# LSTM step: turns and bias in 32-column tiles, x parts and bias of the next group at two places of the step

**Trace summary.** The page is one execution under the profiler, slowest core; times in us unless marked ns, Lnnn a source line. Parts: engine busy times, 40 slices in busy tenths (PEclk is TensorE's granted clock), DMA queues, the critical chain, the costliest instruction groups (busy, mean ns, idle before and its releaser), DMA issues.

```text
span 1658.8 us, 100650 instructions; the slowest of 8 cores (1617.3 to 1658.8 us)
## 1 busy us (share of the span) xinstructions
PE 1500.9 (90%) x46164; PEld 1151.0 (69%) x46164; DVE 635.4 (38%) x2783; ACT 690.0 (42%) x3750; POOL 66.7 (4%) x172
## 2 busy tenths in 40 slices
PE   8963999989999999999999999999899999999998
PEld 3341666667777777777777777777777777777777
DVE  1253457523333333333333333333333333333333
ACT  2242447734444444444444444444344444444444
POOL 2031111100000000000000000000000000000000
PEclk9965559979999999999999999999999999999999
DMA  9106133000000000000000000000000000000000
GB/s 229 42 29 169 25 51 51 2 2 5 6 5 6 5 6 5 6 5 6 5 6 5 6 5 6 5 6 5 6 5 6 5 6 5 6 5 6 5 6 6
DMA packets 15779, 31.90 MB, mean 19 GB/s; under 512 B 2444, under 2 KB 10780, under 8 KB 15100
## 3 DMA queue, kind: packets, MB, share of 16 engines
q1 hardware_dynamic: 15356, 25.46, 7.1%
HBM read 19.36 MB, written 6.09 MB: 15 GB/s over the span
## 4 chain that ended last, share of the span: by engine, by line
issue 73%; PE 5%; POOL 1%; DVE 0%; ACT 0%; POOLq 0%; DVEq 0%
PE g_ig L898 1%; PE g_lf L911 1%; PE g_lf L898 1%; POOL ob L854 1%; PE g_o L898 0%; PE cr L963 0%; PE g_lf L905 0%; PE fill L861 0%; PE g_ig L872 0%; PE g_o L911 0%; PE g_lf L872 0%; PE g_o L872 0%; PE g_ig L865 0%; PE cr L920 0%; ACT tig L979 0%
## 5 line engine op out<-in xcount | busy, mean ns | idle before, releaser
L898 PE MATMUL g_ig<-wh,hs 128*16 128x128 f32 (+3 forms) x7920 | 332.7, 274 | 17.7 <-issue 17.0
L1002 DVE TENSOR_SCALAR sel<-kc,behind 128x8 f32<-128x8 f32 x495 | 114.6, 231 | 451.4 <-ACT over L975 451.4
L898 PE MATMUL g_o<-wh,hs 128*16 128x64 f32 (+3 forms) x7920 | 230.7, 220 | 25.1 <-issue 24.6
L975 ACT ACTIVATE over<-g_lf 128x4 f32<-128x4 f32 x495 | 85.8, 173 | 370.9 <-PE g_lf L898 370.9
L898 PE MATMUL g_lf<-wh,hs 128*16 128x68 f32 (+3 forms) x7920 | 228.2, 227 | 8.2 <-issue 7.4
L898 PEld LDWEIGHTS g_ig<-wh,hs 128*16 128x16 f32 (+3 forms) x7920 | 206.6, 100 | 32.6 <-issue 32.2
L898 PEld LDWEIGHTS g_o<-wh,hs 128*16 128x16 f32 (+3 forms) x7920 | 186.0, 100 | 35.1 <-issue 34.8
L986 ACT ACTIVATE tc<-g_lf 128x4 f32<-128x4 f32 x496 | 86.4, 174 | 293.8 <-PE g_lf L911 293.6
L1020 DVE SCALAR_TENSOR_TENSOR hs<-g_o,tc 128x4 f32<-128x4 f32 x496 | 80.6, 163 | 267.6 <-ACT tc L986 258.1
L979 ACT ACTIVATE tig<-g_ig 128x128 f32<-128x128 f32 x496 | 138.1, 278 | 73.4 <-PE g_ig L898 39.6
L963 PE MATMUL cr<-c,sel 128*24 128x64 f32 (+3 forms) x3952 | 158.5, 226 | 5.2 <-issue 5.2
(11 more groups left out here) (138 smaller groups left out, 2082.9 us busy)
## 6 DMA issues: line engine op xcount, KB each, us to landing
X<-x_dram SPq DMA_DIRECT2D x31, 250.0 KB, 10.7
q_stack<-q_scratch SPq DMA_DIRECT2D x24, 124.0 KB
k_stack<-k_scratch SPq DMA_DIRECT2D x24, 124.0 KB
v_scratch<-vt SPq DMA_DIRECT2D x4, 496.0 KB
vx<-v_scratch SPq DMA_DIRECT2D x4, 496.0 KB
q_scratch<-parts SPq DMA_DIRECT2D x4, 372.0 KB
k_scratch<-parts SPq DMA_DIRECT2D x4, 372.0 KB
wx<-w_ih_dram SPq DMA_DIRECT2D x1, 1040.0 KB
```

The source lines that it names most:

```text
L898: last = nc.tensor.matmul(bank[32 * s:32 * s + m, 0:n], hs[:, at:at + m], wh[:, s, half, cols], start=False, stop=True, skip_group_check=True)
L975: nc.scalar.activation(over[:, :], lf[:, 0:S], ACT.Relu, accum_out=behind[:, :]).then_inc(s_m, 1)
L1002: nc.vector.tensor_scalar(sel[tt][:, ROW * nxt:ROW * (nxt + 1)], const(K_PICK)[:, ROW * tt:ROW * (tt + 1)], behind[:, 0:1], 0.5, ALU.is_gt ...
```

**Timings so far.**

| | before |
|---|---|
| median of 3 runs | 1666.76 us (1666.75 to 1669.55) |
| the profiled execution | 1660.61 us, span of its slowest core 1658.8 us |
| spans of the cores in it | 1617.3 to 1658.8 us |
| PE, PEld busy | 1500.9 us (90%), 1151.0 us (69%), 46164 instructions each |
| DVE, ACT busy | 635.4 us (38%), 690.0 us (42%) |
| granted TensorE clock, 500 to 1600 us | 1.00 |

**Computes.**

```python
def step(carry, x_t):
    h, c = carry
    sel_in = jnp.concatenate([h, c, x_t], axis=-1)
    logits = sel_in @ W_sel.T + b_sel
    onehot = jax.nn.one_hot(jnp.argmax(logits, axis=-1), Sx, dtype=x_t.dtype)
    g_all = (jnp.einsum('bi,sgi->bsg', x_t, W_ih)
             + jnp.einsum('bh,sgh->bsg', h, W_hh) + b_ih + b_hh)
    g = jnp.einsum('bsg,bs->bg', g_all, onehot)
    h2, c2 = _lstm_activate(g, c)
    return ((h2, c2), h2)
```

**Patch.** A turn is issued as four matmuls of 32 output partitions each instead of two of 64. The bias of a bank is issued as four matmuls of 32 output partitions instead of one of 128. The work for the next group, which stood at one place (behind the state parts), is divided: x parts of g_ig (steps 1 and 2 of a group) and of g_o (both in step 3) stay there; the bias of all banks (step 0) and the x parts of g_lf (steps 1 and 2) move to the end of the step, behind cr. A filler that had length 0 is removed.

```diff
                 def bias_part(bank, cols):
-                    nc.tensor.matmul(bank[:, 0:cols.stop - cols.start], place[:, :], bp[:, cols],
-                                     start=True, stop=False, skip_group_check=True)
+                    for s in range(S):
+                        nc.tensor.matmul(bank[32 * s:32 * s + WIN, 0:cols.stop - cols.start], place[:, 32 * s:32 * s + WIN], bp[:, cols],
+                                         start=True, stop=False, skip_group_check=True)
...
-                def prepare(k, stage):
+                def prepare_early(k, stage):
+                    if stage in (1, 2):
+                        x_part(g_ig[k % 2], IG, k, stage - 1)
+                    if stage == 3:
+                        x_part(g_o[k % 2], O, k, 0)
+                        x_part(g_o[k % 2], O, k, 1)
+
+
+                def prepare_late(k, stage):
                     ig, lf, o = g_ig[k % 2], g_lf[k % 2], g_o[k % 2]
                     if stage == 0:
                         bias_part(ig, IG)
                         bias_part(lf, LF)
                         bias_part(o, O)
-                        x_part(ig, IG, k, 0)
-                    if stage == 1:
-                        x_part(ig, IG, k, 1)
-                        x_part(lf, LF, k, 0)
-                    if stage == 2:
-                        x_part(lf, LF, k, 1)
-                        x_part(o, O, k, 0)
-                    if stage == 3:
-                        x_part(o, O, k, 1)
+                    if stage in (1, 2):
+                        x_part(lf, LF, k, stage - 1)
...
                 def turn(bank, stat, which):
-                    for half in range(2):
-                        last = nc.tensor.matmul(bank[HF * half:HF * (half + 1), :], stat[:, :], which[:, half:ROW:2],
+                    for q in range(4):
+                        half, at = q // 2, 32 * (q % 2)
+                        last = nc.tensor.matmul(bank[32 * q:32 * (q + 1), :], stat[:, at:at + 32], which[:, half:ROW:2],
                                                 start=False, stop=True, skip_group_check=True)
                     return last
...
                     if k + 1 < GROUPS:
-                        prepare(k + 1, tt)
-                    if FILL:
-                        keep_clock(FILL)
+                        prepare_early(k + 1, tt)
...
                         last.then_inc(s_crep, 1)
+                    if k + 1 < GROUPS:
+                        prepare_late(k + 1, tt)
```

More of the change, by code:

```diff
@@ L821, in audio_tower @@
             block = p.enter_context(nc.Block())
-            ENTRY_FILL, FILL = 16, 0
+            ENTRY_FILL = 16
             def steps(k):
@@ L923, in _ @@
                 for stage in range(GROUP):
-                    prepare(0, stage)
+                    prepare_early(0, stage)
+                    prepare_late(0, stage)
                 for t in range(T):
```

**Outcome.** The edit cost 12.6% of the run time.

| | before | after |
|---|---|---|
| median | 1666.98 us (1666.75 to 1669.55, 4 runs) | 1875.76 us (1866.57 to 1891.13, 4 runs) |
| the profiled execution, span | 1658.8 us | 1889.3 us |
| PE matmuls, PEld loads | 46164, 46164 | 53228, 53228 |
| PE busy | 1500.9 us (90%) | 1470.2 us (78%) |
| instruction packets on queue q8 | 363 | 418 |

The ratio is 1.1258, with a 95% interval of 1.1178 to 1.1337: 209 us slower, far outside the range that was forecast. The ratios here, and the medians of the last experiment, leave out runs in which the four cores of one die were granted a lower clock and took longer than the other die's.

The account below looks back on a forecast made before the run. The prediction looked to the 496 LSTM steps, with PE busy 1,013 of 1,100 us, and their chain. Terms -24 - 17 + 8 + 22 = -11 us gave 1656 us, set to 1658 us; 1630 to 1694 us 8 times in 10.

Parts of the forecast that it names:

- Emptying the place behind the state parts: First step of each of 124 groups: emptying the place behind the state parts gives back 0.19 us each, -24 us.
- The 32-column turns: Turn of uu on the chain uu, turn, tc, hs: 32-column matmuls save 0.035 us in 496 steps, -17 us.
- The late bias and x parts: Behind cr, ahead of the next c part: g_lf x parts fit, twelve bias matmuls overrun up to 0.1 us, +8 us.
- The stalls without a cause: PE's "issue" stalls, 0.4 us each, roughly one in 256 instructions: if by count, 16% more instructions cost +22 us.
- The way in which the time could rise instead: Turns gain nothing, late bias +20 us, stalls in the denser stream +35 us, against -24 us: about 1698 us; slower 0.34.

Follow-up runs that it names:

- the last experiment: The kernel before with only the new order (bias and g_lf x parts behind cr), bias one matmul a bank, old turns: 1674.07 us, ratio 1.0095.

**Why the prediction was wrong.**

The main cause of the 209 us is the number of instructions on TensorE. In the LSTM a block of 256 instructions of PE (TensorE's 128 matmuls and their 128 weight loads) takes about 3.8 us or more on average, because the blocks don't arrive faster, and the kernel before already ran at that pace: 3.79 us a block from 500 to 1400 us, 3.82 us after the change. The change adds 7064 matmuls and as many loads, 55 blocks, as the packets of the instruction queue count them too (363 before, 418 after), and 55 x 3.8 us = 209 us. That the sum meets the loss to the microsecond is in part luck: measured by themselves, the turns cost 7 us less than their sum and the rest of the change 9 us more.

The forecast was 1658 us, and it went point by point like this.

- *Emptying the place behind the state parts shortens a group's first step by 0.19 us.* On the chain this was right: a clean first step took 2.47 us before and 2.26 us after. In the time it was worth nothing. With the two places alone, at the same count of instructions, the kernel took 1674.07 us against 1658.38, 0.95% more (0.57 to 1.32%) and not 1 to 1.4% less, though its clean first step took 2.28 us. The stalls grew instead, from 60.8 to 71.1 us between 500 and 1400 us. The emptied place wasn't needed for it either: with the turns alone in 32-column tiles a clean first step took 2.29 us (hs from 593.22 to 595.51).
- *The 32-column turns are 0.035 us faster on the chain.* The rows agree as to the sign, with clean steps of 2.26 us against 2.28 to 2.33. The size came from a row that doesn't fit: the 0.22 us of the c part at 1236.03 belong to tiles of 8 columns (128*8). A c part with 32 columns spans 0.24 us in the kernel before, and what is gained is hidden by the stream in the same way:

```profile
1233.27 0.24 PE L905 MATMUL g_lf<-wc,cs 128*32 128x4 f32 x8
```

- *The late bias and x parts fit into the wait ahead of the c part or overrun by up to 0.1 us.* No overrun shows: in the clean first step after the change hs was written from 1216.65 and the c part began at 1216.74, 0.09 us later, as before (1235.94 and 1236.03). The tiles of the bias matter here: with the bias moved to the same place but in one matmul of 128 columns a bank, the c part began 0.25 us after hs (1200.83 and 1201.08).
- *The stalls without a cause come one in 256 instructions at 0.4 us each, so 16% more instructions cost 22 us.* This is the step that failed. The count per block was read rightly and the kind of the cost wrongly: the 22 us came to some 209 us. A stall isn't a toll of fixed length; it is what is left of the 3.8 us when the block's own work is done. Before, with 177.5 instructions a step on average (twice the matmuls: 8 for the c part, 48 for the state parts, 12 for the turns, 8 for cr, and 51 in four steps for the next group), 256 of them were 1.44 steps of about 2.3 us, 3.3 us or somewhat more, and some 0.4 us was left on average; after, with 206, they are 1.24 steps, 2.8 us, and 1.0 us is left. The stalls seen after the change are 0.74 to 1.17 us.
- *The way in which the time could rise instead*, stalls growing by 35 us and a late bias of 20 us, named the right term but gave it a sixth of its size.

The runs tell the parts apart. The turns alone, on the kernel before, gave 1831.05 us, against 1661.75. Twelve small matmuls a step whose result nobody reads, the turns untouched, gave 1859.12 to 1881.18 us, so it is neither the tile shape of the turns nor what they compute. With the turns put back and the rest of the change kept it was 1703.47 us: 42 us above the kernel before, where 8.6 more blocks would be 33. The turns alone (169 us) and the rest alone (42 us) make 211 us together. And with the x parts of the next groups left out, 46 blocks fewer, it was 1567.24 us, 95 us less. There the chain of 2.28 us a step is about as long as the stream's time for a step, a block came every 4.07 us, TensorE waited for VectorE 271 times, and the stalls without a releaser fell from 60.8 us to 14.7 us in 900 us, so that not all of the 175 us (46 blocks at 3.8 us) came out.

The trace of the kernel before held the number, though not the proof. In its window of 500 to 1600 us there are 37115 matmuls and 37103 loads, 290 blocks in 1100 us at 3.79 us. That fits a fixed time for a block as well as steps of about 2.3 us with a toll of 0.4 us. The 55 blocks that the change adds, at 3.79 us instead of 0.4 us, would have given 1876 us. What told the two apart was a changed count of instructions.

The Trainium skill, "Runtime: NRT & Kernel Launch", section "Instruction fetch mechanics", says that the engines' instruction memory is refilled in blocks of 16 KiB, 256 instructions, and that crossing such a boundary is mostly hidden. The trace agrees with the block, at 16.4 KB a packet and 256 instructions from stall to stall. It disagrees with the hiding: here crossings set the time of the whole LSTM, and the measurement decides.

The 3.8 us are a cycle that the trace shows. In the kernel after, PE resumes 1.38 us (the median) after the end of an instruction packet, the next packet starts 1.17 us later and takes about 1.14 us: 3.7 us from stall to stall. The kernel before has the same, 1.42, 1.18 and 1.09 us. Left open is why the next packet starts no earlier, and what the 1.4 us after its end are. Nor is it shown why the new order alone costs 1%. The small matmuls cost some 40 us more than the turns, and that goes with the clock: in one execution the core at 0.943 took 1802.2 us and the core at 0.907 took 1857.3 us, with the same instructions. The granted clock fell from 1.00 to 0.95 in the LSTM after the change; as a block took 3.79 and 3.82 us at the two, it can carry little of the loss (0.03 us in some 400 blocks is 12 us).

**What to carry to other kernels.**

Before work on TensorE is split into smaller tiles, divide the engine's instructions (matmuls and loads) in a stretch by 256 and the stretch by that number: where a block comes near 3.8 us, as here, each further instruction costs about 15 ns, at both places tried here (within the turns and behind cr), and a shorter chain brought nothing. In such a kernel the way to less time is fewer instructions (wider tiles, fewer passes, less work in small pieces) until the chain of waits is the limit again. An idle time of "issue" that cuts through a row of independent matmuls, again and again after the same number of them, is the sign of it; the packets of the instruction queue, one for each such stall, confirm it.

**What the runs showed of the hardware.**

- Blocks of 256 PE instructions came at 3.79, 3.82, 3.76, 3.82, 3.81 and 3.81 us in six kernels with 178 to 206 PE instructions a step, each on its slowest core, and at 4.07 us where the chain was about as long as the stream. The eight cores of the kernel before lay between 3.73 and 3.80 us.
- Dense stretches run far faster than that mean: the 16 matmuls of a state part after the change started within 0.25 us (the first at 1204.28, the next bank's first at 1204.53), so the mean pace is not that of issuing.
- From stall to stall runs a cycle: resumption, 1.17 us, start of the next instruction packet, about 1.14 us, its end, 1.38 us, resumption (medians of the kernel after).
- TensorE was less busy and yet at a lower granted clock after the change: 76% busy and 0.95, against 92% and 1.00, in the window of 500 to 1600 us.
